# The front of the last stage's first block, moved into the last group of attention

## What was changed

Block 0's projection and its transposes become two more fills of TensorE among the last group's: "project" ahead of tile 17 of the last group's second unit, and "turn_x" ahead of tile 0 of its last unit; VectorE standardises (event "rescale") ahead of tile 6 of the third unit. The loads of blocks 0 and 1 are issued at step 22 of group 6. GpSimd normalises both, splits block 0's output, adds the biases, and splits the modulated input. ScalarE takes the root at step 14 of the last group. VectorE modulates. The buffers of this front lie in the memory of `v_nat` and of the stacks `kst0` and `qst0`, `y` moves to the memory of the other stacks, and `hT2` is two pairs. `attention_over` no longer waits for the last output copy and stores; TensorE waits for the last copy only ahead of block 0's first down product. The front of block 1 and the later ones stays where it was.

```diff
-EVENTS = max_events()
-
-FILLS = [i for i, ev in enumerate(EVENTS) if ev[0] in ("max", "turn")]
+def with_front(events):
+
+
+    def tile(u, k):
+        return [i for i, ev in enumerate(events) if ev[:2] == ("max", u)][k]
+
+    at = {tile(NU - 3, 17): ("project", 0), tile(NU - 2, 6): ("rescale", 0), tile(NU - 1, 0): ("turn_x", 0)}
+    return [x for i, ev in enumerate(events) for x in ([at[i]] if i in at else []) + [ev]]
+
+
+EVENTS = with_front(max_events())
+
+FILLS = [i for i, ev in enumerate(EVENTS) if ev[0] in ("max", "turn", "project", "turn_x")]
 FILL_OF = {i: e for e, i in enumerate(FILLS)}
 NF = len(FILLS)
 LAST_FILL = {u: max(e for e, i in enumerate(FILLS) if EVENTS[i][:2] == ("max", u)) for u in range(NU)}
 TURN_FILL = {u: next(e for e, i in enumerate(FILLS) if EVENTS[i] == ("turn", u)) for u in range(NU)}
+TURN_X_FILL = next(e for e, i in enumerate(FILLS) if EVENTS[i][0] == "turn_x")
+
+LOAD_FRONT, ROOT_FRONT = LAST_OF_G[NG - 3] + 22, FIRST[NU - 4] + 14
...
+    if ev[0] in ("project", "turn_x"):
+        return 4000 if ev[0] == "project" else 1100
     return 300 if ev[0] == "turn" else 2 * len(ev[3]) * ev[5] + 60
...
-        y = f("y", [P, 2, TT, D])
+        xhat2 = f("xhat2", [P, TT, D])
+        hf2 = f("hf2", [P, KC, BLK])
+        hT2 = [f.pair("hT2_0", [P, KC, BLK])]
...
+        hT2.append(f.pair("hT2_1", [P, KC, BLK]))
+        y_low = f("y_low", [P, TT, D])
+        y = f("y", [P, 2, TT, D])
...
             eng.wait_ge(bound, 12)
             eng.wait_ge(pv_done, NS)
-            eng.wait_ge(o_out, NU)
             eng.wait_ge(ffn_lo, 2 * W_PIECES)
-            for q in range(2):
-                eng.wait_ge(o_stored[q], 16 * O_DMAS * NU // 2)
...
+                    if n == LOAD_FRONT:
+                        sp.wait_ge(v_wide, NG)
+                        for q in range(2):
+                            sp.wait_ge(o_stored[q], 16 * O_DMAS * HG * NJ // 2)
+                            sp.wait_ge(rden_stored[q], 16 * HG // 2)
+                        load(0)
+                        load(1)
...
-                attention_over(sp)
+                load(2)
                 for q in range(2):
+                    sp.wait_ge(o_stored[q], 16 * O_DMAS * NU // 2)
                     sp.wait_ge(rden_stored[q], 16 * NG // 2)
-                for i in range(3):
-                    load(i)
                 for i in range(NBLK):
...
+                normalise_o(0)
+                pool.wait_ge(o_norm, 1)
+                pool.tensor_copy(oT[0][:], o_raw[:, 0]).then_inc(o_hi, 1)
+                pool.wait_ge(o_hi, 1)
+                pool.tensor_tensor(oT[1][:], o_raw[:, 0], oT[0][:].bitcast(F32), ALU.subtract).then_inc(o_lo, 1)
+                biases(0)
+                normalise_o(1)
+                pool.wait_ge(max_red, TURN_X_FILL + 1)
+                pool.tensor_copy(hT2[0][0][:], hf2[:]).then_inc(front_hi, 1)
+                pool.wait_ge(front_hi, 1)
+                pool.tensor_tensor(hT2[0][1][:], hf2[:], hT2[0][0][:].bitcast(F32), ALU.subtract).then_inc(h2_lo, 1)
                 attention_over(pool)
-                normalise_o(0)
-                biases(0)
                 for i in range(NBLK):
-                    if i + 1 < NBLK:
+                    if 1 <= i < NBLK - 1:
...
+                    if ev[0] == "project":
+                        pe.wait_ge(o_lo, 1)
+                        pe.wait_ge(small_lo, 4)
+                        output(bank).then_inc(fill_done, 1)
+                        return
+                    if ev[0] == "turn_x":
+                        pe.wait_ge(xhat2_done, 1)
+                        for k in range(KC):
+                            for t in range(TT):
+                                last = pe.transpose(ps[:, bank + k, t * P:(t + 1) * P],
+                                                    xhat2[:, t, k * P:(k + 1) * P], ident[:])
+                        last.then_inc(fill_done, 1)
...
-                pe.wait_ge(o_out, NU)
-                pe.wait_ge(zg_set, 1)
-                project_out(0)
-                turn_x(0)
                 route_in(0)
...
+                    if i == 0:
+                        pe.wait_ge(o_out, NU)
                     down(i, 0)
...
+                    if n == ROOT_FRONT:
+                        root2(0)
...
                 attention_over(act)
-                o_high(0)
-                root2(0)
-                modulate2(0)
                 exponentials(0, z1_sub, z1_exp)
...
+                def gated(i, bank):
+                    q, b = i % 2, BLOCKS[i] // NJ
+                    return dve.tensor_tensor(x1[:, q], ps[:, bank:bank + 2, :].rearrange("p a (t d) -> p (a t) d", t=2),
+                                             gates[:, 0, b:b + 1, :].broadcast_to((P, TT, D)), ALU.mult)
...
+                def add_x(i):
+                    q = i % 2
+                    dve.wait_ge(xbias_done, i + 1)
+                    dve.tensor_tensor(x1[:, q], x1[:, q], xs2[:, q], ALU.add).then_inc(x1_done, 1)
+                    dve.wait_ge(x1_done, i + 1)
+                    statistics(dve, link, x1[:, q], stats2, mv2, var2)
...
+                def front_residual(e):
+                    dve.wait_ge(fill_done, e + 1)
+                    dve.wait_ge(st_done, 4 * (LAST_OF_G[NG - 2] + 1))
+                    dve.wait_ge(bound, 11)
+                    gated(0, S_BANK + 2 * (e % 2)).then_inc(max_red, 1)
+                    dve.wait_ge(max_red, e + 1)
+                    add_x(0)
+
+                def front_modulate(e):
+                    b = BLOCKS[0] // NJ
+                    dve.wait_ge(fill_done, e + 1)
+                    for k in range(KC):
+                        last = dve.tensor_scalar(hf2[:, k, :], ps[:, S_BANK + 2 * (e % 2) + k, :],
+                                                 mod[:, b, 2, k:k + 1], mod[:, b, 3, k:k + 1], ALU.mult, ALU.add)
+                        if k < KC - 1:
+                            link(last, wait=False)
+                    last.then_inc(max_red, 1)
...
+                    if ev[0] == "project":
+                        front_residual(FILL_OF[i])
+                    if ev[0] == "rescale":
+                        standardise_x1(0)
+                    if ev[0] == "turn_x":
+                        front_modulate(FILL_OF[i])
...
-                low_o(0)
-                residual(0)
-                standardise_x1(0)
-                low2(0)
                 route_in(0)
```

More of the change, by code:

```diff
@@ L113, in loaded_before @@
     ev = EVENTS[FILLS[e]]
+    if ev[0] in ("project", "turn_x"):
+        return LAST_OF_G[NG - 2] + 4
     g, J = UNITS[ev[1]]
@@ L213, in build_program @@
         mx = keep("mx", [P, 2, 2, 2, 4, NJ])
+        stats2 = keep("stats2", [P, TT, 6])
+        mv2 = keep("mv2", [P, TT, 2])
+        rstd2 = keep("rstd2", [P, TT])
         v_at = keep.at
@@ L283, in build_program @@
         hid = f.pair("hid", [P, FC, BLK])
-        stats2 = f("stats2", [P, TT, 6])
-        mv2 = f("mv2", [P, TT, 2])
-        rstd2 = f("rstd2", [P, TT])
         gmax = f("gmax", [P, TT])
@@ L328, in build_program @@
         ffn_hi, ffn_lo, bound = sem("ffn_hi"), sem("ffn_lo"), sem("bound")
+        front_hi = sem("front_hi")
         o_in = [sem(f"o_in{q}") for q in range(2)]
@@ L496, in load_w, with load @@
                     sp.dma_start(w2_in[:, D:D + ZC], ar2[k * P:(k + 1) * P, :]).then_inc(w_in, 16)
-                for n in range(NS):
+                def load(i):
+                    n, q = BLOCKS[i], i % 2
+                    until(sp, o_lo, i - 1)
+                    for k in range(KC):
+                        sp.dma_start(o_raw[:, q, k, :],
+                                     o_feat[n // NJ, 0, k * 8:(k + 1) * 8, :,
+                                            n % NJ * BLK:(n % NJ + 1) * BLK]).then_inc(o_in[q], 16)
+                        sp.dma_start(rd[:, q, k, :],
+                                     rden_rows[n // NJ, n % NJ, k * 8:(k + 1) * 8, :].unsqueeze(1)
+                                     .broadcast_to((8, HD, BLK))).then_inc(o_in[q], 16)
+                    until(sp, x1_done, i - 1)
+                    sp.dma_start(xs2[:, q], xb_in[n]).then_inc(x2_in[q], 16)
+                for n in range(NS):
+                    if n == LOAD_FRONT:
[5 more added lines that the diff above has]
+                        load(1)
                     for u in range(NU):
@@ L522, in _ @@
                         store_rden(g)
[L525 to L536, removed]
                 def store(i):
@@ L783, in mask, with output @@
                     return last
+                def output(bank):
+                    for t in range(TT):
+                        last = product(pe, ps[:, bank + t // 2, t % 2 * D:(t % 2 + 1) * D],
+                                       lambda i, k: oT[i][:, k, t * P:(t + 1) * P],
+                                       lambda i, k: wout_p[i][:, k, :], KC)
+                    return last
                 def fill(e):
@@ L869, in project_out @@
```

(45 more changed lines are left out.)

## What the kernel has to compute

```python
h = _layernorm(x, axis=-1) * (1 + ca) + sa
x = x + ga * _L0_attn_ref(h, L0_attn_W_qkv, L0_attn_b_qkv, L0_attn_W_out, L0_attn_b_out)
h = _layernorm(x, axis=-1) * (1 + cb) + sb
x = x + gb * _L0_ffn_ref(h, L0_ffn_W1, L0_ffn_b1, ...)

# _L0_attn_ref ends with
attn = jax.nn.softmax(logits, axis=-1)
o = jnp.einsum('bhqk,bhkd->bhqd', attn, v)
o = o.transpose(0, 2, 1, 3).reshape(n, seq_len, EMBED)
return o @ W_out.T + b_out

# _L0_ffn_ref, with _mole applied twice
gates = jax.nn.softmax(jnp.einsum('bsd,de->bse', x, Rw), axis=-1)
base = jnp.einsum('bsd,dh->bsh', x, W) + b
z = jnp.einsum('bsd,edr->ebsr', x, A)
zg = z * jnp.transpose(gates, (2, 0, 1))[..., None]
lora = jnp.einsum('ebsr,erh->bsh', zg, Bm)
return base + SCALING * lora
```

## The kernel as it stood

| what | value |
|---|---|
| median of 3 runs (lowest, highest) | 1347.57 us (1342.74, 1353.38) |
| the profiled execution: its time, its span | 1346.0 us, 1344.3 us |
| TensorE busy (PE) | 1219.6 us, 91% of the span |
| VectorE busy (DVE) | 937.7 us, 70% |
| ScalarE busy (ACT) | 803.9 us, 60% |
| GpSimd busy (POOL) | 176.4 us, 13% |
| mean granted clock of TensorE | 0.95 of full |
| chain that ended last, by engine | PE 67%, DVE 16%, ACT 8%, issue 4%, DMA 2%, SPq 2% |

### Its profile

The page is one execution under the profiler, slowest core; times in us unless marked ns, Lnnn a source line. Parts: engine busy times, 40 slices in busy tenths (PEclk is TensorE's granted clock), DMA queues, the critical chain, the costliest instruction groups (busy, mean ns, idle before and its releaser), DMA issues.

```text
span 1344.3 us, 23667 instructions
## 1 busy us (share of the span) xinstructions
PE 1219.6 (91%) x9456; PEld 709.6 (53%) x9456; DVE 937.7 (70%) x1247; ACT 803.9 (60%) x1616; POOL 176.4 (13%) x149
## 2 busy tenths in 40 slices
PE   6987889999999999999999999999962999999997
PEld 6775333444443444444344444434321888888886
DVE  5867898887788887787887777855203476666653
ACT  4441466777677777677776677777641445445542
POOL 5206500001021000000000000000003123323310
PEclk9997899999999999999999899999865899999998
DMA  5792230120140030031021031000004011112200
GB/s 165 251 297 110 50 62 10 47 60 27 49 121 27 16 90 12 18 93 29 10 76 40 10 87 44 9 9 11 10 24 136 0 53 49 48 41 64 63 17 32
DMA packets 58118, 79.53 MB, mean 59 GB/s; under 512 B 12680, under 2 KB 28752, under 8 KB 58008
## 3 DMA queue, kind: packets, MB, share of 16 engines
q1 hardware_dynamic: 58008, 78.01, 20.1%
HBM read 47.57 MB, written 29.62 MB: 57 GB/s over the span
## 4 chain that ended last, share of the span: by engine, by line
PE 67%; DVE 16%; ACT 8%; issue 4%; DMA 2%; SPq 2%; POOL 0%; ACTq 0%; DVEq 0%; POOLq 0%
PE ps L841 20%; PE ps L823 17%; PE ps L803 8%; PE ps L917 6%; PE ps L375 6%; ACT prob L1022 6%; PE ps L779 5%; DVE mx L1177 4%; DVE hid_lo L1289 4%; DVE xhat L403 2%; DVE stats L393 1%; SPq L437 1%; ACT o_sb L1013 1%; DMA xs<-in_x 1%; DVE x L1243 1%
## 5 line engine op out<-in xcount | busy, mean ns | idle before, releaser
L1022 ACT ACTIVATE prob<-ps 128x512 f32<-128x512 f32 (+3 forms) x1280 | 598.0, 536 | 259.2 <-PE ps L779 135.1
L1177 DVE TENSOR_REDUCE mx<-ps 128x2 f32<-128x1024 f32 (+1 forms) x512 | 592.1, 1188 | 173.6 <-PE ps L803 99.5
L823 PE MATMUL ps<-qst,kst 64*128 64x512 f32 (+3 forms) x1280 | 381.6, 450 | 13.2 <-ACT prob L1022 7.3
L823 PEld LDWEIGHTS ps<-qst,kst 64*128 64x128 f32 x1280 | 175.3, 187 | 324.4 <-ACT prob L1022 282.9
L841 PE MATMUL ps<-prob,vw 128*32 128x512 f32 (+3 forms) x2560 | 307.7, 553 | 9.6 <-ACT o_sb L1013 9.6
L803 PE MATMUL ps<-kst,qst 62*128 62x512 f32 (+3 forms) x1280 | 247.4, 417 | 20.9 <-DVE mx L1177 17.3
L803 PEld LDWEIGHTS ps<-kst,qst 62*128 62x128 f32 x1280 | 125.8, 192 | 63.6 <-DVE mx L1177 55.1
L779 PE MATMUL ps<-mask_kh,eye_h 64*128 64x128 bf16 x1024 | 100.6, 226 | 0.0
L841 PEld LDWEIGHTS ps<-prob,vw 128*32 128x32 f32 x2560 | 51.8, 109 | 74.8 <-ACT prob L1022 41.7
L1289 DVE TENSOR_TENSOR hid_lo<-hidf,hid_hi 128x512 fp32r<-128x512 f32 x64 | 72.8, 1178 | 13.9 <-ACT hid_hi L1066 13.9
L1173 DVE TENSOR_REDUCE mx<-ps 128x4 f32<-128x512 f32 x64 | 59.7, 955 | 21.6 <-PE ps L779 21.5
(11 more groups left out here) (150 smaller groups left out, 1392.3 us busy)
## 6 DMA issues: line engine op xcount, KB each, us to landing
qk_parts<-parts SPq DMA_DIRECT2D x32, 512.0 KB, 5.3
qst<-qk_parts SPq DMA_DIRECT2D x192, 64.0 KB, 2.3
kst<-qk_parts SPq DMA_DIRECT2D x192, 64.0 KB, 2.3
xs<-in_x SPq DMA_DIRECT2D x16, 512.0 KB, 7.6
o_all<-o_sb SPq DMA_DIRECT2D x32, 256.0 KB
o_raw<-o_all SPq DMA_DIRECT2D x16, 256.0 KB
rd<-rden_rows SPq DMA_DIRECT2D x16, 256.0 KB
out<-y SPq DMA_DIRECT2D x8, 512.0 KB, 3.2
```

Source lines behind the costliest of these rows:

```text
L823: last = pe.matmul(ps[:, banks[par], 0:BLK - skip], kst[g % 2][rows, pair, t * P:(t + 1) * P], qst[g % 2][rows, pair, J * BLK + skip:(J + ...
L1022: act.activation(prob[:, n % P_BUFS, h, 0:width], ps[:, L_BANK + i % L_BUFS, 0:width], ACT.Exp).then_inc(exp_done, 1)
L1177: dve.tensor_reduce(mx[:, u % 2, :, pairs[0], r, cb], ps[:, bank:bank + 2, 0:width], AX, ALU.max).then_inc(max_red, 1)
```

## On the chip

The changed kernel takes 1313.80 us (median of 4 runs, 1311.24 to 1316.99), the kernel before beside it 1345.80 us: 32.0 us less by the medians. The profiled execution after is the longest of the four (1316.99 us, span 1315.0), so its span is 29.3 us shorter than that of before.

What follows compares the result with a forecast made beforehand. The prediction took a serial chain, no engine's rate, to bound the seam between attention and the last stage. 1347.6 - 42.6 saved + 6.5 paid inside attention = 1311.5; it predicted 1312 us, range 1304 to 1321.

Steps and rivals of the forecast that it cites:

- The seam's saving: Between attention's last copy and block 0's routing product: taking the serial chain out lets the product follow at once, 42.6 us saved.
- Routing's product and the clearing of zg meet: Behind the seam: the 5.3 us product ends at about 1004.2 us, zg's clearing at 1004.06, so no saving is lost.
- Projection and transposes: Inside attention on TensorE: 24 projection matmuls estimated at 3 us at full clock, eight transposes at 1 us.
- VectorE's part: Inside attention: block 0's front gives VectorE 8 to 12 us of work, which fits in its idle 15 of 40 us.
- The root's table loads: Inside attention on ScalarE: two loads of 1.28 us; only three logit banks run ahead, so 2.5 us charged to TensorE.
- The sum: Whole kernel: 1347.6 us less 42.6 at the seam plus 6.5 inside attention gives 1311.5 us.
- The clock behind the seam: Granted clock, 0.50 from 1040 to 1052 us, may rise some microseconds sooner or stay low longer; moves only the range.
- The way to the other side: Projection and root stall attention, clock halves for its rest: some 45 us lost, about 1355 us; slower by over 1%: 0.01.

## Review

### Why the prediction was right, and which of its terms was mis-sized

The forecast was 1312 us, from a range of 1304 to 1321; the kernel takes 1313.8.

**The main cause.** Block 0's front was a serial chain between attention and the last stage, in which TensorE had nothing else to do, and the change took it out of there. Between the start of the last attention copy and the routing product, the seam, lay 42.6 us (998.93 to 1041.48) before, and nothing after (1011.64 and 1011.57). Three kernels split this: issuing the loads early and dropping the waits for the last copy and stores, with the computing left in its place, gave 14.8 us of it and a kernel of 1330.6 us; moving the computing too, but with the old waits for the last copy, stores and clearing, left a gap of 5.4 us and gave 1319.9 us; the full change gave 1313.8 us.

**The seam's saving, forecast as 42.6 us.** Right, to a tenth.

**Routing's product and the clearing of zg meet, so nothing is lost.** Right: in the changed kernel the clearing of zg on VectorE ends at 1016.78, the product took 5.3 us at half clock, and VectorE's maximum follows it at 1016.91.

**Projection and transposes cost TensorE about 4 us inside attention.** Right. In the changed kernel the 24 matmuls take 3.04 us and the eight transposes 1.09 us, both at full clock. With the root made a plain copy, the last group takes 108.1 us; with the same attention code as before and the clock equally at 1.00 until 980 us, in the kernel with early loads alone, it takes 103.2 us. The difference, 4.9 us, leaves 0.8 us for anything else of the front.

**VectorE's part, forecast as 8 to 12 us of work, fits in its idle time.** Right, nearly; it was about 7.4 us of work. The sums and statistics follow the projection in one burst, from 911.52 to 915.86, and TensorE waits 0.76 and 0.29 us for the maxima behind it.

**The root's table loads cost TensorE 2.5 us.** This is the term that was mis-sized. Both loads and the root took 2.9 us on ScalarE (930.63 to 933.52), and TensorE then waited 2.37 us, which is what was charged; but the granted clock behind that wait was 0.50 until about 947 us, and the forecast had the clock fall only as an unlikely disaster. TensorE's wait in the changed kernel:

```profile
933.97 0.58 PE L875 MATMUL ps<-qst,kst 64*128 64x256 f32 x1 [2.37 <-ACT prob L1074]
```

and its window behind it:

```profile
934.00:946.00 12.00, 12.00 (x85) 6.12 (x85) 4.62 (x5) 6.46 (x16) 0.00 (x0) 0.50 0.01 5
```

With the root as a plain copy (block 0's result is then not the reference's) the whole kernel takes 5.1 us less (0.9716 against 0.9754 of the kernel before), and with one root alone added to the kernel before it takes 3.4 us more (1.0025). So the term is 3.4 to 5.1 us, though each of these two comes with an interval of several microseconds. The traces give a like size: the last group's first unit took 50.8 us in the changed kernel and 49.0 with the old waits put back, both with the root, and 45.5 with the plain copy, which is 3.5 to 5.3 us for the root. What is firm is the wait and the lower clock in each trace that has the root there.

The Trainium skill, "ScalarE: Activation LUTs", section "What ACT_TABLE_LOAD costs", gives about 1283 ns for the load and about 2.66 us for a whole switch to another set, with a drain. This case's trace agrees with the load (1.28 us) and not with the drain: the root starts at 931.92, 0.01 us after the load ends, and two switches with a root between them took 2.9 us in all. The measurement decides.

**The sum.** Attention's price was forecast as 6.5 us; by the medians it is 42.6 - 32.0 = 10.6 us, and by the ratio of 0.9754, a saving of 33.1 us, it is 9.5. Projection, transposes and VectorE's burst are 4.9 of it and the root 3.4 to 5.1; what is left over, at most 2.3 us, can't be told from the spread between executions.

**The clock behind the seam, forecast to move only the range.** Right: from the routing product's start to the end it is 302.8 us before and 303.4 us after.

**The way to the other side**, a fall of the clock for the rest of attention, came in small: about 13 us at half clock behind the root.

### What to carry to other kernels

A serial chain at the border between two stages can be worth nearly its whole length, if it depends on nothing that the end of the first stage makes: here all 42.6 us went from the seam, and 32 to 33 us from the kernel. Read it from the last product before to the first after, and look separately at the waits, the loads and the computing in it. What it costs inside the busy stage is the time of the engine that bounds that stage plus what holds up its feeders: here 4 us of matmuls that were easy to see, and a function on ScalarE that needs another table, which held the exponentials for 2.9 us and cost more through TensorE's clock than the forecast had. A root placed where no exponential is waited for, or done without the table, should save that; only the second was run here, with a plain copy in the root's place.

### What the runs showed of the hardware that was not expected

A single wait of TensorE of 2.37 to 2.38 us, behind the two table loads, was followed by a granted clock of 0.73, 0.93 and 0.80 between 925 and 950 us in the three runs that had it (the change; the change with the old waits; the root alone), and by 1.00 in the three that lacked it (the kernel before, the change with a plain copy for the root, the early loads alone). How long the lower clock lasts differs from run to run: by windows of 2 us, about 13, 3 and 10 us in these three. Nor is such a wait needed for it: in the kernel before the clock was 0.50 from 964 to 972 us, and TensorE's longest wait between 950 and 980 us was 0.51 us. What brings it down there stays open.

The same attention code, unchanged, took 107.9 us for the last group in one execution and 103.2 us in another. From 960 to 980 us the granted clock was 0.74 in the first:

```profile
960.00:980.00 20.00, 18.14 (x113) 6.73 (x111) 3.28 (x6) 12.70 (x27) 0.00 (x0) 0.74 0.04 16
```

and 1.00 in the second (the kernel with early loads alone):

```profile
960.00:980.00 20.00, 17.13 (x141) 6.70 (x137) 3.28 (x6) 14.82 (x33) 0.00 (x0) 1.00 0.04 16
```

So a single trace can't size a term of a few microseconds in this stage.

Part of the old chain was slow beside GpSimd. The four standardising instructions of block 0 took 5.43 us at the seam before, while GpSimd ran two products of 2.34 and 2.39 us beside them. VectorE and GpSimd in the timeline of the kernel before:

```profile
1030.60 2.34 POOL L672 TENSOR_TENSOR o_raw<-o_raw,rd 128x1024 f32<-128x1024 f32 x1
1030.66 5.43 DVE L403 TENSOR_SCALAR xhat<-x,mv,rstd 128x256 f32<-128x256 f32 x4
1032.90 2.39 POOL L677 TENSOR_TENSOR xs<-xs,boutg 128x1024 f32<-128x1024 f32 x1
```

One by one, the first two lasted 2.43 us each, until just behind the end of each of GpSimd's two products (1032.94 and 1035.29), and the two behind them, with GpSimd idle, took 0.72 us together. VectorE in the timeline of the kernel before:

```profile
1030.66 2.43 DVE L403 TENSOR_SCALAR xhat<-x,mv,rstd 128x256 f32<-128x256 f32 x1
1033.01 2.43 DVE L403 TENSOR_SCALAR xhat<-x,mv,rstd 128x256 f32<-128x256 f32 x1
1035.36 0.72 DVE L403 TENSOR_SCALAR xhat<-x,mv,rstd 128x256 f32<-128x256 f32 x2
```

The two other kernels that kept this front at the seam show the same (5.42 and 5.43 us). In the other 45 sets of four in the six traces GpSimd ran nothing beside them, and they took 1.38 or 1.39 us. So VectorE was held up by GpSimd, and about 4 us of the old seam were this; no run took the two apart at the seam itself. Inside attention, with GpSimd idle, in the changed kernel:

```profile
932.87 1.38 DVE L419 TENSOR_SCALAR xhat<-x,mv,rstd 128x256 f32<-128x256 f32 x4
```
